# The projection z rounded straight from PSUM, in a row order laid out by the host

### What does this kernel compute?

```python
# layer 0
x = layernorm(x + relu((adj @ x) @ W.T + b))
# layer 1
q = x @ Wq.T + bq;  k = x @ Wk.T + bk;  v = x @ Wv.T + bv
a = q @ k.T / sqrt(256) + adj + adj
x = layernorm(x + softmax(a) @ v)
```

### What does the change do?

The host lays the tiles' rows of `x` and the columns of `adjT` out in score order, so the first layer's rows come out in it; the columns of `adj` are permuted to fit. ScalarE's bias pass rounds z from PSUM into the high part, and VectorE takes the low part as (PSUM + bias) - high. The copy `z_raw`, the matrix `to_score` and its matmul are gone. The load of the second layer's residual rows gathers them in the new order. The order of instructions is otherwise as before.

```diff
-            sp.dma_start(to_score[:, :], to_score_in).then_inc(order_loaded, 16)
...
-                    sp.dma_start(resid[:, slot], x1b_dram[t]).then_inc(x1b_loaded[slot], 16)
+                    sp.dma_start(resid[:, slot], x1b_dram[t].rearrange("(i s) d -> s i d", s=QUADS)).then_inc(x1b_loaded[slot], 16)
...
-            pe.wait_ge(c_summed, GROUPS)
-            pe.matmul(t_bank[1][:, SC:SC + TILES], to_score[:, :], c_raw[:, :], start=True, stop=True
-                      ).then_inc(c_moved, 1)
...
-                    act.activation(z_raw[:, half, :].rearrange("p (w i s) -> p s w i", w=GT, s=QUADS),
-                                   banks[half].rearrange("p (w s i) -> p s w i", w=GT, s=QUADS),
-                                   ACT.Identity, bias=bz_col[:, half:half + 1]).then_inc(z_biased, 1)
-                    act.wait_ge(z_biased, HALVES * g + half + 1)
-                    act.activation(z_stage[:, slot, HI, half], z_raw[:, half, :], ACT.Copy).then_inc(zv_hi, 1)
+                    act.activation(z_stage[:, slot, HI, half], banks[half], ACT.Identity,
+                                   bias=bz_col[:, half:half + 1]).then_inc(zv_hi, 1)
...
-            def z_lo(i, slot):
+            def z_lo(i, slot, banks=s_bank):
                 g = 2 * i + slot
                 for half in range(HALVES):
                     dve.wait_ge(zv_hi, 4 * g + half + 1)
-                    lo_part(z_stage[:, slot, LO, half], z_raw[:, half, :], z_stage[:, slot, HI, half]
-                            ).then_inc(zv_ready, 1)
+                    dve.scalar_tensor_tensor(out=z_stage[:, slot, LO, half], in0=banks[half],
+                                             scalar=bz_col[:, half:half + 1],
+                                             in1=z_stage[:, slot, HI, half].bitcast(F32),
+                                             op0=ALU.add, op1=ALU.subtract).then_inc(zv_ready, 1)
...
-            dve.wait_ge(c_moved, 1)
-            dve.tensor_scalar(c_all[:, :], t_bank[1][:, SC:SC + TILES], c_const[:, :], None, ALU.add
+            dve.wait_ge(c_summed, GROUPS)
+            dve.tensor_scalar(c_all[:, :], c_raw[:, :], c_const[:, :], None, ALU.add
                               ).then_inc(c_ready, 1)
...
+    def key_order(a):
+        return a.reshape(SC, WC, QUADS, S, -1).transpose(0, 2, 1, 3, 4).reshape(a.shape)
...
+    adj_keys = key_order(score_order(adj_tiled.T)).T
...
-        "x": np.ascontiguousarray(x.reshape(TILES, P, D)),
+        "x": np.ascontiguousarray(score_order(x)).reshape(TILES, P, D),
...
-            adj_tiled.reshape(TILES, P, AC, JA, P).transpose(0, 4, 2, 3, 1)).reshape(TILES, P, AC, ACW),
-        "adj": np.ascontiguousarray(bank_order(score_order(adj))).reshape(TILES, P, N),
+            score_order(adj_tiled).reshape(TILES, P, AC, JA, P).transpose(0, 4, 2, 3, 1)).reshape(TILES, P, AC, ACW),
+        "adj": np.ascontiguousarray(bank_order(score_order(adj_keys))).reshape(TILES, P, N),
```

More of the change, by code:

```diff
@@ L66, with two_layers @@
 AX_X = mybir.AxisListType.X
-def two_layers(nc, xT, x, adjT, adj, w0T, wq, wk, wvT, b0, bq, bk, bv, eye, to_tile_in,
-               to_score_in, out):
+def two_layers(nc, xT, x, adjT, adj, w0T, wq, wk, wvT, b0, bq, bk, bv, eye, to_tile_in, out):
     z_dram = nc.dram_tensor("z_scratch", (TILES, P, 2, HALVES, P), F32, kind="Internal").ap()
@@ L91, in two_layers @@
     ident = at("ident", [P, P], F32, R_SPLIT)
-    to_score = at("to_score", [P, P], F32, R_SPLIT + KB // 2)
     u_all = at("u_all", [P, D], F32, R_SPLIT + KB)
@@ L101, in two_layers @@
     z_stage = at("z_stage", [P, 2, 2, HALVES, BANK], F32R, R_WORK + 8 * KB)
-    z_raw = at("z_raw", [P, HALVES, BANK], F32, R_WORK + 24 * KB)
     b0_all = at("b0_all", [P, D], F32, R_WORK + 36 * KB)
@@ L198, in two_layers @@
         c_summed = sem("c_summed")
-        c_moved = sem("c_moved")
         c_ready = sem("c_ready")
         zv_product = sem("zv_product")
-        z_biased = sem("z_biased")
         zv_hi = sem("zv_hi")
@@ L347, in _ @@
             for slot in range(2):
-                sp.dma_start(resid[:, slot], x1b_dram[slot]).then_inc(x1b_loaded[slot], 16)
+                sp.dma_start(resid[:, slot], x1b_dram[slot].rearrange("(i s) d -> s i d", s=QUADS)).then_inc(x1b_loaded[slot], 16)
             store_z(GROUPS // 2 - 1, 0)
@@ L487, in _ @@
             aggregate(TILES - 1, 1, True, range(AC // 2))
-            pe.wait_ge(order_loaded, 32)
+            pe.wait_ge(order_loaded, 16)
             pe.wait_ge(w_ready, 3)
@@ L938, in _ @@
             group(GROUPS // 2 - 1, 0)
-            z_lo(GROUPS // 2 - 1, 1)
+            z_lo(GROUPS // 2 - 1, 1, o_bank)
             def add_adj(i, slot, c):
@@ L1284 @@
         "to_tile": to_tile,
-        "to_score": np.ascontiguousarray(to_tile.T),
     }
```

### What did one profiled run look like?

How to read it: one execution, slowest core, us unless ns; L and a number is a source line. 1 busy time by engine, 2 the same in 40 slices (tenths; PEclk the granted TensorE clock), 3 DMA queues, 4 the chain that set the end, 5 groups by cost and what they waited for, 6 DMA issues and landing times. The chain is left out here.

```text
span 1179.3 us, 23014 instructions
## 1 busy us (share of the span) xinstructions
PE 1154.1 (98%) x6266; PEld 999.3 (85%) x6266; DVE 853.8 (72%) x1640; ACT 496.8 (42%) x741; POOL 608.3 (52%) x1085
## 2 busy tenths in 40 slices
PE   7999999999999999999999999999999999999994
PEld 7888888888888888888888888888888888888884
DVE  6765565665665686788787877877877877877875
ACT  6534333333342474354343343343343344344342
POOL 0277777777777630353453453453453444444453
PEclk9999999999999999999999999999999999999998
DMA  7666666667666478988787787888788877889862
GB/s 270 208 217 235 216 220 231 218 222 233 216 220 212 153 221 228 228 219 221 212 221 213 204 220 211 205 215 215 204 220 213 202 222 214 200 216 219 204 174 67
DMA packets 153096, 249.33 MB, mean 211 GB/s; under 512 B 16560, under 2 KB 111664, under 8 KB 153072
## 3 DMA queue, kind: packets, MB, share of 16 engines
q1 hardware_dynamic: 148560, 236.71, 72.4%
q0 software_dynamic: 4512, 12.33, 3.1%
HBM read 160.89 MB, written 20.97 MB: 154 GB/s over the span
## 5 line engine op out<-in xcount | busy, mean ns | idle before, releaser
L1210 POOL TENSOR_TENSOR pT_split<-pT,pT_split 128x512 fp32r<-128x512 f32 x126 | 163.9, 1301 | 336.2 <-ACT pT_split L758 335.4
L474 PE MATMUL o_bank<-rhs_split,a_split 128*128 128x512 f32 x1024 | 321.7, 395 | 0.0
L758 ACT ACTIVATE pT_split<-pT 128x512 fp32r<-128x512 f32 x252 | 145.4, 624 | 254.4 <-DVE pT L977 163.1
L582 PE MATMUL o_bank<-rhs_split,pT_split 128*128 128x512 f32 x1024 | 247.4, 393 | 3.2 <-ACT pT_split L758 3.2
L817 DVE TENSOR_TENSOR pT_split<-pT,pT_split 128x512 fp32r<-128x512 f32 x126 | 160.1, 1271 | 117.4 <-ACT pT_split L758 114.7
L477 PEld LDWEIGHTS o_bank<-rhs_split,a_split 128*128 128x128 f32 x1024 | 192.4, 188 | 45.5
L582 PEld LDWEIGHTS o_bank<-rhs_split,pT_split 128*128 128x128 f32 x1024 | 189.5, 188 | 41.7 <-ACT pT_split L758 2.6
L684 ACT ACTIVATE a_split<-a_raw 128x1024 fp32r<-128x1024 f32 x128 | 135.5, 1061 | 208.4 <-DMA a_raw<-in_adjT 173.2
L751 ACT ACTIVATE scores<-scores,exp_bias 128x1024 f32<-128x1024 f32 x128 | 146.0, 1142 | 158.6 <-DVE exp_bias L970 158.6
L477 PE MATMUL o_bank<-rhs_split,a_split 128*128 128x256 f32 x1024 | 201.2, 278 | 0.0
L411 PE MATMUL s_pair<-x1T_split,z_tile 128*128 128x512 f32 x512 | 200.1, 391 | 0.0
(11 more groups left out here) (112 smaller groups left out, 1102.2 us busy)
## 6 DMA issues: line engine op xcount, KB each, us to landing
a_raw<-in_adjT SPq DMA_DIRECT2D x128, 512.0 KB, 6.0
dealt<-scores SPq DMA_DIRECT2D x512, 128.0 KB, 3.4
adj_ring<-in_adj SPq DMA_DIRECT2D x126, 512.0 KB, 4.7
z_scratch<-z_stage SPq DMA_DIRECT2D x32, 256.0 KB, 3.3
z_tile<-z_scratch SPq DMA_DIRECT2D x32, 256.0 KB, 4.1
x_raw<-in_xT SPq DMA_DIRECT2D x8, 512.0 KB, 4.2
resid<-in_x SPq DMA_DIRECT2D x32, 128.0 KB, 2.3
x_scratch<-normed POOLq DMA_DIRECT2D x32, 128.0 KB, 2.4
```

What stands on the lines that cost most here:

```text
L474: pe.matmul(o_bank[slot][:, :], a_split[:, slot, c, HI, cols], rhs_split[:, jt, :, :], start=(jt == 0), stop=False)
L582: pe.matmul(o_bank[slot][:, :], pT_split[:, piece % 4, HI, k, :], rhs_split[:, piece * GT + k, :, :], start=(piece == 0 and k == 0), stop= ...
L1210: pool.tensor_tensor(pT_split[:, PP * c % 4, LO], turned[:, 0:GT], pT_split[:, PP * c % 4, HI].bitcast(F32), ALU.subtract).then_inc(pT_lo_ ...
```

### How long did it take before?

| what | value |
|---|---|
| time, median of 3 | 1180.75 us (1180.48 to 1180.79) |
| profiled execution | 1181.08 us, span 1179.3 us |
| TensorE busy | 98% |
| VectorE busy | 72% |
| ScalarE busy | 42% |
| GpSimd busy | 52% |
| granted TensorE clock | 0.997 of full |
| busy of 10 us, TensorE, 400 to 410 us | 8.19 |
| busy of 10 us, TensorE, 410 to 420 / 420 to 430 / 430 to 440 / 440 to 450 us | 9.59 / 9.59 / 9.18 / 9.60 |
| busy of 10 us, TensorE, 460 to 470 us (second layer) | 10.00 |

### What was predicted before the run?

TensorE was taken to bound the groups and the second layer; 3.4 + 0.4 us of waits, nearly 1 us of restarts and 0.2 us for a matmul gave about 5.0 us saved: 1175.8 us, 8 times in 10 between 1173.8 and 1178.0.

### What happened to the run time?

Change in run time: +5.8%.

The kernel after takes 1249.24 us (median of 4, 1246.32 to 1251.87) against 1180.62 us before (median of 4, 1179.86 to 1180.79): ratio 1.0582, 95% interval 1.0569 to 1.0594. The profiled execution took 1251.87 us, its span is 1250.1 us and the mean granted TensorE clock 0.985.

The account below looks back on a forecast made before the run.

Parts of the forecast that it names:

- The residual load gathers rows of the same 1 KB: Second layer's residual load: the new layout of the inputs costs nothing, as the gathered rows stay 1 KB each.
- The slower way named in the prediction: Second layer: late residual load, VectorE waits ahead of a transpose, TensorE loses 0.2 us in 32 tiles, 1182 us; slower 0.03.
- The second layer is bound by TensorE throughout: Second layer: TensorE sets its pace, so an earlier start is kept to the end.
- The groups: Eight groups of 512 rows, about 395 to 451 us: TensorE's wait for VectorE's low part goes entirely, about 5.0 us saved.
- 3.4 + 0.4 us: Groups: TensorE's waits for VectorE's low part of the transposed rows, which the change would remove.
- restarts behind the waits: Groups: TensorE's restart after each wait costs a little beyond the wait; nearly 1 us, an estimate.
- a small matmul that fell away: Groups: the matmul that moved c is removed, saving 0.2 us.
- 1.5 us earlier: In a group, the transposed rows' low part should end some 1.5 us earlier, against a TensorE wait of about 0.5.
- the 0.69 expected: Groups: VectorE's low part of z, read from PSUM, takes about 0.69 us each, 16 x 0.6 = 9.5 us less.
- A gain of 7 us: Eight groups, in a follow-up's forecast: shorter by 7 us according to the traces, giving about 1174 us from 1180.6.

### Why was the prediction wrong?

**The main cause.** The change makes the second layer's residual load gather its rows in four runs, with the four as outermost dimension. Such a load is carried by 4 of the 16 DMA engines, 32 rows of 1 KB on each, and the transfers behind it land late: the next `adj` chunk in 6.4 us where it took 4.7, the dealt probabilities in 4.4 where they took 3.4 (medians). With that load alone put back into storage order the kernel took 1175.08 us instead of 1249.24; with that load alone put into the kernel before it took 1257.37 instead of 1180.92; with 8 runs in place of 4 it took 1175.25; with four blocks of adjacent rows, so four-way but without the 4 KB steps, 1252.01. The number of engines shows in the completion packets, 384 = 32 x 12 fewer over the 32 loads.

The Trainium skill's page "DMA: Bandwidth & Descriptors" states this in its section "Why a DMA increments its semaphore by 16 and not by 1": the engines used are the largest number up to 16 that divides the slowest dimension (of a size other than 1) of both access patterns. The completion counts of 4, 8 and 16 runs agree; which of the engines are taken no run here shows.

**"The residual load gathers rows of the same 1 KB" and costs nothing: this step failed.** The prediction put the re-ordered load of the second layer's residual rows at nothing, since its rows keep their size. It looked at the size of a row, and not at the nesting of the pattern. With the same size and number of rows, the load in four runs makes the kernel 74.2 us slower than the load in storage order (1249.24 against 1175.08).

**The slower way named in the prediction had the wrong victim and a size ten times too small.** It had VectorE wait for the late residual rows, 0.2 us a tile for TensorE, 1182 us. VectorE never waits for them. It waits for the transfers issued behind them: 56.2 us in total for the next `adj` chunk (2.6 before) and 37.5 us for the dealt probabilities (1.4 before). Then ScalarE, which rounds the transposed probabilities, waits 245.0 us for VectorE's transposes (163.1 before), and TensorE waits 52.4 us for that rounding (`pT_split`; 3.2 before). The loss was 2.3 us a tile.

**"The second layer is bound by TensorE throughout" held before and not after.** The step left out that the DMA engines were nearly as full: between 500 and 1150 us TensorE was busy 650.00 of 650 us before, with a DMA share of 0.81. After, TensorE is busy 606.96 us of that stretch and the DMA share is 0.93. Before and after (columns: stretch, busy of PE, PEld, DVE, ACT and POOL, granted clock, DMA share, GB/s):

```profile
500.00:1150.00 650.00, 650.00 (x3334) 557.08 (x3334) 510.44 (x1055) 273.61 (x473) 295.36 (x526) 1.00 0.81 211
...
500.00:1150.00 650.00, 606.96 (x2985) 506.02 (x2984) 457.90 (x943) 243.75 (x421) 261.73 (x470) 0.98 0.93 190
```

The share is the time that packets took and not their bytes: it rose while the rate fell from 211 to 190 GB/s. In this kernel a transfer off the critical path was not free. That the high share before is what made it so is inferred; no run had the four-way load at a lower share.

**TensorE's waits cost more than themselves.** After the change the profile has stretches at a lower clock behind such waits (columns as above):

```profile
540.00:550.00 10.00, 8.01 (x33) 6.00 (x32) 7.85 (x17) 5.47 (x9) 4.73 (x4) 0.97 0.75 190
550.00:560.00 10.00, 10.00 (x48) 8.61 (x47) 7.30 (x14) 3.78 (x8) 2.52 (x3) 0.86 1.08 192
560.00:570.00 10.00, 10.00 (x53) 8.55 (x53) 5.44 (x17) 2.23 (x4) 3.08 (x14) 1.00 0.86 180
```

A wait of 2.00 us ended at 548.74; the granted clock averages 0.97 in the stretch of 10 us that holds it and 0.86 in the next, between its levels of 2.4 and 1.2 GHz. Over the span the mean is 0.985, where it was 0.996 with the load in storage order. If that difference is all lost work, it is about 0.011 x 1250 = 14 us (an estimate). The two profiled executions differ by 1250.1 - 1173.5 = 76.6 us. TensorE is idle for 49.5 us more of it (71.1 against 21.6), which is the 52.4 - 3.4 = 49 us of longer waits, and busy for 27.1 us more (1179.0 against 1151.9) with the same 6264 matmuls. Of these 27.1 us, 25.0 lie in the matmuls of the probabilities, right behind the waits (406.2 against 381.2 us busy). About half of them is the clock, by the estimate; the other half was not taken apart.

**The groups behaved as predicted, and the gain was sized well.** The argument was that z's low part on VectorE held up the transposed rows' low part, on which TensorE waited 3.4 + 0.4 us, and that a pass from PSUM would free it; with nearly 1 us for restarts behind the waits and 0.2 us for a small matmul that fell away, 5.0 us in all. From the first matmul of the groups to the first score matmul TensorE took 447.82 - 393.64 = 54.18 us before. TensorE's timeline of the kernel after with the load in storage order:

```profile
393.25 0.40 PE L405 MATMUL s_pair<-x1T_split,w_split 128*128 128x512 f32 x1
...
441.85 0.39 PE L405 MATMUL s_pair<-x1T_split,z_tile 128*128 128x512 f32 x1
```

That is 48.60 us, 5.58 less, and the whole kernel was 5.75 us faster in that form (1175.08 against the 1175.8 that was forecast). TensorE's idle time in the stretch fell from 3.93 us (54.18 - 50.25 busy) to 0.09 (48.60 - 48.51), so the waits went entirely, as predicted, though the longest of them was 1.8 us and VectorE's low part was put only 1.5 us earlier. The other 1.74 us is less busy time for the same matmuls, where the prediction had nearly 1 us and named no row for it; what it is made of was not taken apart. The second layer gave nothing of it back. The z low part took 0.75 us each, not the 0.69 expected, off TensorE's path. A gain of 7 us, expected before the kernel ran with that load in storage order, was read from VectorE's first score operation (450.88 us before, 443.57 after), which in the kernel before stood in a queue behind the z low parts; TensorE's own start is the one that counts.

**VectorE's wait for GpSimd.** The low part of z, with both inputs in SBUF, took up to 2478 ns while GpSimd's product ran, and at most 752 ns with one input in PSUM. The Trainium skill's page "SBUF — State Buffer", section "SBUF: two separate sides", states a lock that VectorE with two SBUF inputs and GpSimd reading SBUF hold in turn; the trace agrees. The operation changed together with where its input lies, and no run takes the two apart.

### What carries over to other kernels?

When a load is reordered, look at the outermost dimension of the pattern on both sides, and count the completion packets: 16 a load or fewer. In a kernel whose DMA share is above 0.8, one 128 KB load a tile on 4 engines cost 6%, though nothing waited for that load itself; a factor of at least 8 as outermost dimension cost nothing here, and four loads of 32 rows brought the kernel, with its rows in the right order, back to the time of before (1181.86 us), without the gain of the groups. Read waits for all transfers, not only for the one that was changed.

### What did the runs show of the hardware?

The cost of the split is not proportional to the load on an engine: 32 rows of 1 KB on each of 4 engines cost 74 us over 32 tiles, 16 rows on each of 8 nothing that is measured. Why it sets in between the two is open. The trace does not tell which engine moves a packet, so what happens on the four loaded ones is inferred from counts and from late landings. The three-dimensional load is also slower to issue, 0.64 us against 0.34. That cost nothing: with sixteen runs the issue took 0.62 us and the kernel 1174.90 us, against 1175.08 with the load in storage order.
